# Engine loops written out in a gated routing and expert kernel

### What does this kernel compute?

```python
# attention-like part; hidden = layernorm(x), Wg = Wu = Wd = ctx_2048
expert_ids = minimum(clip(token_ids, 0, 24999) // 6250, 3)
for e in range(4):
    g = silu(einsum('bsd,fd->bsf', hidden, Wg[e]))
    u = einsum('bsd,fd->bsf', hidden, Wu[e])
    y = einsum('bsf,df->bsd', g * u, Wd[e])
    out = where((expert_ids == e)[..., None], y, out)
x = x + tanh(g_xattn[0]) * out

# feed-forward part; h0 = layernorm(x), F2 = 352
gate_probs = softmax(einsum('bd,ed->be', h0.mean(axis=1), gate_W))
topk_vals, topk_idx = top_k(gate_probs, 2)
topk_vals = topk_vals / topk_vals.sum(axis=-1, keepdims=True)
h = gelu(einsum('bsd,bkdf->bksf', h0, W1[topk_idx]) + b1[topk_idx][:, :, None, :])
eo = einsum('bksf,bkfd->bksd', h, W2[topk_idx]) + b2[topk_idx][:, :, None, :]
x = x + tanh(g_ffn[0]) * einsum('bk,bksd->bsd', topk_vals, eo)
```

### What does the change do?

Every hardware loop (`Fori`) becomes a Python loop, so that each iteration has instructions of its own with constant addresses and wait values. The drain at the end of a batch on TensorE goes, and what waited for its count waits for `o_done`, which the last products of the batch raise. The indirect transfers read their row numbers straight from the tables `get_rows` and `put_rows`, without a copy to a small buffer.

```diff
-        primed = (pair_done, o_taken, out_stored, gelu_done, a2_ready)
+        primed = (o_taken, out_stored, gelu_done, a2_ready)
...
+        def wait_pair(engine, b, s):
+            if s == 0:
+                engine.wait_ge(pair_done, b + 1)
+            else:
+                engine.wait_ge(o_done, TT * (b + 1))
...
# SyncE
-            with sp.Fori(0, PREP // RING) as k:
+            for k in range(0, PREP // RING):
...
-                    if not isinstance(b, int):
-
-                        wait_apart(sp, lo_done[s], len(PARTS) * b, waited)
+                    if b > 0:
+                        sp.wait_ge(lo_done[s], len(PARTS) * b)
...
-            with sp.Fori(0, B - 1) as b:
+            for b in range(0, B - 1):
...
# GpSimd
             def gather(j, r):
-                if isinstance(j, int):
-                    rows = get_rows[:, j:j + 1]
-                else:
-                    chain.run(pool.tensor_copy(get_idx[:, r:r + 1], get_rows[:, bass.ds(j, 1)]), apart=True)
-                    rows = get_idx[:, r:r + 1]
                 pool.indirect_dma_start(x_ring[:, r * DS:r * DS + D], None, x_rows,
-                                        bass.IndirectOffsetOnAxis(rows, 0)).then_inc(gathered[r], 16)
+                                        bass.IndirectOffsetOnAxis(get_rows[:, j:j + 1], 0)).then_inc(gathered[r], 16)
...
             def scatter(j, r):
-                chain.run(pool.tensor_copy(put_idx[:, r:r + 1], put_rows[:, bass.ds(j, 1)]))
                 pool.wait_ge(x1_ready, j + 1)
...
-                pool.indirect_dma_start(x1_rows, bass.IndirectOffsetOnAxis(put_idx[:, r:r + 1], 0),
+                pool.indirect_dma_start(x1_rows, bass.IndirectOffsetOnAxis(put_rows[:, j:j + 1], 0),
...
-            with pool.Fori(0, LOOPED // RING) as k:
-                chain.at = steps + k * (STEPS * RING)
+            for k in range(0, LOOPED // RING):
...
# VectorE
-            with dve.Fori(2, PREP) as j:
-                chain.at = steps + (j - 2) * STEPS
+            for j in range(2, PREP):
...
-                wait_primed(dve, pair_done, 2 * b + s)
+                if 2 * b + s > 0:
+                    wait_pair(dve, *divmod(2 * b + s - 1, 2))
...
-            with dve.Fori(0, B - 1) as b:
-                chain.at = steps + b * STEPS_OF_BATCH
+            for b in range(0, B - 1):
                 batch(b, True)
...
# ScalarE
-            with sc.Fori(2, PREP) as j:
+            for j in range(2, PREP):
...
-                if not (isinstance(b, int) and b == 0 and s == 0):
-                    wait_primed(sc, pair_done, 2 * b + s - 1)
+                if b > 0:
+                    wait_pair(sc, b - 1, s)
...
-            with sc.Fori(0, B - 1) as b:
-                warming.at = warm_before + b * WARMED_IN_BATCH
+            for b in range(0, B - 1):
                 batch(b, True)
...
# TensorE
-            with pe.Fori(2, PREP) as j:
+            for j in range(2, PREP):
                 tile_step(j)
...
-                pe.drain().then_inc(pair_done, 1)
-
-            with pe.Fori(0, B - 1) as b:
+
+            for b in range(0, B - 1):
                 batch(b, True)
             batch(B - 1, False)
```

More of the change, by code:

```diff
@@ L199, in flamingo_kernel @@
         get_rows = sb("get_rows", [P, TILES], U32)
-        put_idx = sb("put_idx", [P, RING], U32)
-        get_idx = sb("get_idx", [P, RING], U32)
         gates_in = sb("gates_in", [1, 2])
@@ L396, in _ @@
             gather(RING - 1, RING - 1)
-            STEPS = 3
-            steps = chain.at
-            with pool.Fori(0, LOOPED // RING) as k:
-                chain.at = steps + k * (STEPS * RING)
+            for k in range(0, LOOPED // RING):
                 for r in range(1, RING + 1):
@@ L408, in _ @@
                     gather(j + RING - 1, r - 1)
-            chain.at = steps + LOOPED // RING * (STEPS * RING)
             for j in range(LOOPED + 1, TILES):
@@ L607, in _ @@
             rows_statistics(3)
-            STEPS = 4
-            steps = chain.at
-            with dve.Fori(2, PREP) as j:
-                chain.at = steps + (j - 2) * STEPS
+            for j in range(2, PREP):
                 a_low(j - 1)
@@ L617, in _ @@
                 rows_statistics(j + 2)
-            chain.at = steps + (PREP - 2) * STEPS
             def ffn_normalise(b, ts=range(TT)):
@@ L707, in _ @@
             split_low(0, 0, 2)
-            steps = chain.at
-            STEPS_OF_BATCH = 6 + 2 * FC
             def batch(b, more):
@@ L729, in batch @@
                 finish(b)
-            with dve.Fori(0, B - 1) as b:
-                chain.at = steps + b * STEPS_OF_BATCH
+            for b in range(0, B - 1):
                 batch(b, True)
-            chain.at = steps + (B - 1) * STEPS_OF_BATCH
             batch(B - 1, False)
@@ L869, in batch @@
                         split_high(b + 1, 0, piece)
-            warm_before = warming.at
-            WARMED_IN_BATCH = 3
-            with sc.Fori(0, B - 1) as b:
-                warming.at = warm_before + b * WARMED_IN_BATCH
+            for b in range(0, B - 1):
                 batch(b, True)
-            warming.at = warm_before + (B - 1) * WARMED_IN_BATCH
             batch(B - 1, False)
```

### What did one profiled run look like?

One profiled execution on the slowest core, in us unless ns is written; L12 is line 12 of the kernel. 1 busy time (PEld: TensorE's weight loads), 2 busy tenths in 40 slices (PEclk: granted clock), 3 DMA queues, 4 the chain that ended last, 5 costly groups with the idle time before them and its releaser, 6 DMA issues.

```text
span 309.6 us, 5332 instructions
## 1 busy us (share of the span) xinstructions
PE 285.7 (92%) x1390; PEld 226.1 (73%) x1391; DVE 207.3 (67%) x457; ACT 113.5 (37%) x197; POOL 73.5 (24%) x124
## 2 busy tenths in 40 slices
PE   1968999999998999999798699899998999999995
PEld 1856888878886878878576577678776777877874
DVE  7897687687776896878494555566554764656033
ACT  1772322222322225624471164262552544423010
POOL 4540055455554565522440000000000000000000
PEclk9999999999999999999999599999999999999999
DMA  6931022322263222349104009540194403930003
GB/s 216 366 103 34 0 68 68 101 70 70 82 192 100 68 102 71 84 137 315 45 34 141 32 4 294 212 136 0 43 312 154 136 0 97 277 138 0 0 2 136
DMA packets 21482, 34.34 MB, mean 111 GB/s; under 512 B 1864, under 2 KB 10062, under 8 KB 21468
## 3 DMA queue, kind: packets, MB, share of 16 engines
q1 hardware_dynamic: 18400, 24.16, 24.5%
q0 software_dynamic: 3040, 9.98, 10.0%
q10 hardware_dynamic: 28, 0.02, 0.0%
HBM read 24.97 MB, written 9.19 MB: 110 GB/s over the span
## 4 chain that ended last, share of the span: by engine, by line
PE 61%; issue 11%; DVE 11%; POOL 9%; DMA 4%; ACT 2%; POOLq 1%; DVEq 1%; SPq 0%; ACTq 0%
PE bank L936 17%; PE bank L912 13%; PE bank L914 12%; PE bank L913 12%; POOL x_scratch L381 3%; PE bank L1018 2%; POOL x_ring L380 2%; POOL x_ring L368 2%; PE bank L927 2%; DVE ctx_lo L588 1%; DMA x_scratch<-x_ring,put_idx 1%; DMA x_ring<-in_x,get_rows 1%; PE bank L920 1%; DMA raw_ctx<-x_scratch 1%; DVE x_ring L554 1%
## 5 line engine op out<-in xcount | busy, mean ns | idle before, releaser
L912 PE MATMUL bank<-ctx_lo,w_hi 128*128 (+3 forms) x96 | 38.8, 405 | 4.2 <-issue 2.5
L912 PE MATMUL bank<-w_lo,ctx_hi 128*128 128x512 f32 (+1 forms) x96 | 38.6, 402 | 0.0
L913 PE MATMUL bank<-w_hi,ctx_hi 128*128 128x512 f32 (+1 forms) x96 | 38.0, 395 | 0.0
L914 PE MATMUL bank<-w_hi,ctx_lo 128*128 128x512 f32 (+1 forms) x96 | 37.9, 395 | 0.0
L914 PE MATMUL bank<-ctx_hi,w_lo 128*128 (+3 forms) x96 | 37.8, 394 | 0.0
L913 PE MATMUL bank<-ctx_hi,w_hi 128*128 (+3 forms) x96 | 37.7, 393 | 0.0
L669 DVE TENSOR_SCALAR ctx_hi<-raw_ctx,mix 128x512 fp32r<-128x512 f32 x16 | 7.9, 496 | 33.0 <-ACT raw_ctx L825 32.9
L658 DVE TENSOR_TENSOR w_lo<-w_raw,w_hi 128x512 fp32r<-128x512 f32 (+2 forms) x24 | 27.8, 1174 | 2.7 <-ACT w_hi L817 2.7
L825 ACT ACTIVATE raw_ctx<-bank,b1T 128x512 f32<-128x512 f32 x16 | 11.0, 688 | 44.8 <-PE bank L914 43.1
L758 ACT ACTIVATE a<-bank 128x512 f32<-128x512 f32 x19 | 11.4, 598 | 42.5 <-PE bank L936 40.3
L753 ACT ACTIVATE aT_hi<-bank 128x512 fp32r<-128x512 f32 x18 | 10.8, 598 | 43.6 <-PE bank L927 43.6
(11 more groups left out here) (162 smaller groups left out, 533.6 us busy)
## 6 DMA issues: line engine op xcount, KB each, us to landing
raw_ctx<-x_scratch SPq DMA_DIRECT2D x16, 257.0 KB, 3.1
raw_ctx<-in_ctx SPq DMA_DIRECT2D x4, 1024.0 KB, 8.0
w_raw<-in_L_ffn_W SPq DMA_DIRECT2D x8, 512.0 KB
out<-raw_ctx SPq DMA_DIRECT2D x16, 256.0 KB, 2.1
w_raw<-in_L_ffn_W SPq DMA_DIRECT2D x8, 448.0 KB, 6.0
w_raw<-in_L_ffn_W SPq DMA_DIRECT2D x8, 256.0 KB, 2.9
w_raw<-in_L_ffn_W SPq DMA_DIRECT2D x8, 192.0 KB
x_scratch<-x_ring,put_idx POOLq DMA_INDIRECT x19, 3.2
```

The source lines that it names most:

```text
L912: pe.matmul(dst, s_hi, m_lo, start=first, stop=False)
L913: pe.matmul(dst, s_hi, m_hi, start=False, stop=False)
L914: return pe.matmul(dst, s_lo, m_hi, start=False, stop=last)
```

### How fast was the old version?

| | |
|---|---|
| median of 3 runs | 311.21 us (308.79 to 312.49) |
| span of the profiled execution | 309.6 us |
| TensorE matmul (PE), busy | 285.7 us, 92% of the span |
| VectorE (DVE), busy | 207.3 us, 67% |
| ScalarE (ACT), busy | 113.5 us, 37% |
| GpSimd (POOL), busy | 73.5 us, 24% |
| chain that ended last | PE 61%, issue 11%, DVE 11%, POOL 9%, DMA 4% |
| instruction queues (q8 and q14) | 14 packets, 0.17 MB |

### What happened to the run time?

Faster: a run takes 3.1% less time than it did.

The kernel after takes 301.75 us (median of 4 runs, 301.0 to 303.31) against 311.32 us for the kernel before beside it: the ratio is 0.9692, with a 95% interval of 0.9647 to 0.9736. The profiled execution's span fell from 309.6 to 299.8 us.

What follows compares the result with a forecast made beforehand. The prediction took TensorE, busy for 92% of the span, to bound the kernel. It summed 1.7 us in the tile loop and 2.5 us at the batch ends to 4.2 us, giving 307.0 us, range 303.8 to 309.5.

Steps and rivals of the forecast that it cites:

- the tile loop: TensorE's eight looped tiles: 53.31 us against 51.6, so 1.7 us lost to GpSimd's round, all counted as gain.
- the batch ends: Three batch ends where TensorE waits 1.05, 0.99 and 0.49 us for drain and jump back: 2.5 us counted as gain.
- the wait for the second batch's rows: TensorE's wait near 170 us: said to stay, set by the last scatter, with code there already written out.
- GpSimd stands 1.70 us at its loop's end: Tile loop: GpSimd stands 1.70 us before the inverse root the next normalisation needs; read as its round costing TensorE time.
- only stretches in which TensorE stands still can give time back: Whole kernel: TensorE is busy for 92% of the span, so only its idle stretches were counted as possible gain.
- The way to the other side: Instruction fetch during transfers: two more microseconds of issue per batch and tile group cost about 8 us, giving 315 us.

### Why was the prediction too small?

The prediction was 307.0 us, a gain of 4.2 us: 1.7 in the tile loop and 2.5 at the batch ends. The kernel took 301.75 us, a ratio of 0.9692 or 9.6 us. The direction and both places were right; a third place, the wait for the second batch's rows, was said to give nothing, and the terms of the first two were smaller than what the tile stage and the batch ends gave.

The main cause of the measured outcome is that TensorE stands still less. When both kernels were given dummy products that keep TensorE busy through its wait for the second batch's rows, so that its clock stays up in both (mean granted clock 0.997 to 1.000), the change still made the kernel 0.974 of what it was (0.9644 against 0.990 of the kernel before): 8.1 of the 9.6 us. The profiles before and after, whose spans are 9.8 us apart, place 7.7 us: 3.0 at the batch ends, 2.4 in the tile stage, 1.3 in the wait for the second batch's rows, and 1.0 inside the first three batches. Nearly all of the rest, 2.2 us, is a stretch behind that wait which ran at half clock before and at full clock after. The sum of the prediction put the wait and the clock behind it at nothing, 3.5 us together; what else it missed is 0.7 us in the tile stage, 0.5 at the batch ends and 1.0 inside the batches.

- **The tile loop gains 1.7 us.** Right in size: eight tiles went from 53.31 to 51.63 us. Right in mechanism for the greater part: with GpSimd's part alone written out in the kernel before (310.25 us), eleven tiles became 1.67 us shorter, of the 2.40 us that the whole change takes from them. It needs the other engines' loops as well, for with GpSimd's loop and copies put back into the kernel after (302.62 us), the first eight tiles kept 6.45 us. That fits a round of gather, landing, statistics, root and next gather that costs time only where it exceeds TensorE's tile; no run changed the length of that round alone.
- **GpSimd stands 1.70 us at its loop's end.** Misread as GpSimd's own time. The trace of the kernel before has GpSimd waiting there 1.74 us for VectorE, and VectorE for gathered rows: that gather took 4.7 us to land while the first batch's rows were loaded, and 3.4 us is what its neighbours took. This one tile holds 0.93 of the 1.7 us. In the kernel after with GpSimd's part alone put back, VectorE's statistics waited 1.28 us at this place, and the three tiles there lost 1.4 us. In the kernel after the gather took as long (5.2 us) and the tiles kept 6.45 us, so these three gained a further 0.72 us (20.08 to 19.36), which the sum left out.
- **The batch ends give 2.5 us.** Right in mechanism, undersized. The sum took the idle time that the chain prints as "issue", 1.05, 0.99 and 0.49 us. That time begins at the modelled end of the last matmul. From matmul to matmul the gaps were 1.44, 1.38 and 0.88 us, and back-to-back matmuls start 0.23 us apart, so 1.21 + 1.15 + 0.65 = 3.0 us could go, and went. TensorE's loop and drain put back brought gaps of 1.40, 1.43 and 0.88 us again, and 305.22 us. The two ends with a jump back lose 0.56 and 0.50 us more than the third, which has the same drain and falls out of the loop. The Trainium skill says in "Runtime: NRT & Kernel Launch", section "Instruction fetch mechanics", that a taken branch forces a fetch, and a stall, when its target is not in the part of the program that the engine holds. The trace shows no such fetch here: from 185 to 270 us, where both jumps lie, the instruction queues of the kernel before moved no packet. What the jump's half microsecond consists of stays open.
- **The wait for the second batch's rows stays, because the last scatter sets it and the code there was written out already.** This is the step that failed. The scatter sets only the earliest time at which the rows can be loaded, and the code written out there was that of the tiles; SyncE's loop over the batches, which begins right behind the landing of the last scatter, was not. SyncE had to enter that loop and work out addresses before it issued the load. The load was issued 1.20 us behind the landing before and 0.06 us after, and TensorE's wait fell from 3.93 to 2.61 us. With SyncE's loop alone put back into the kernel after (303.88 us), the load came 1.22 us behind the landing again and the wait grew to 3.63 us; with it alone written out in the kernel before (310.78 us), the load came 0.06 us behind the landing and the wait fell to 2.26 us.
- **The clock was not in the sum.** The prediction began by saying that only stretches in which TensorE stands still can give time back. But behind this wait the granted clock was half (1.2 instead of 2.4 GHz) in the profile of before, and products took 0.43 instead of 0.23 us; that stretch cost 2.17 us more than after. With dummy products through the wait, the kernel before ran at full clock in all six executions and took 0.990 of its time, 3.1 us less (0.3 of them from a shorter batch end, and in its profile 0.4 from an earlier end of the wait). The Trainium skill, "TensorE: Matmul & The Clock Gate", section "What's actually happening", has it that activity releases a throttle which is otherwise on; these runs agree. But a shorter wait does not ensure full clock: half clock followed it too in the kernel before with only SyncE's loop written out (a wait of 2.26 us), in the kernel after with TensorE's loop put back (1.88 us) and in the kernel after with GpSimd's part put back (2.65 us). The change makes it rarer: the mean granted clock was 0.986 to 0.994 in all 17 executions of the kernel before, and of the four of the kernel after one had 0.992 and the others 0.997 to 1.000. What it still costs the kernel after is not settled; filling its wait too gave 0.9644 instead of 0.9692, with intervals that overlap.
- **The products inside a batch.** Left out. In the first three batches they took 0.2 to 0.4 us less each (36.00 against 35.61 us for the second), 1.0 us in all. TensorE's own loop brings back only 0.1 us a batch of it; which engine's loop holds the rest was not isolated.
- **The way to the other side, that longer code must be brought in.** More code was brought in, 0.27 MB by the instruction queues instead of 0.17, but at no cost that shows: each wait of TensorE listed for the kernel after ends with the work of another engine or with a transfer.

### What carries over to other kernels?

When loops are written out, look at every engine that stands between a landing and the next issue, above all the one that only issues transfers: it is never "busy" in a profile, yet its loop entry delayed the load behind one of TensorE's two longest waits by 1.2 us here. Measure a stall from the start of the last instruction to the start of the next, less the usual step, rather than by the idle time that a chain prints. And where TensorE waits for some microseconds, look at the granted clock behind the wait before saying what the wait is worth; filling it with dummy products is a cheap way to price it.

### What was unexpected of the hardware?

The length of TensorE's wait did not tell whether half clock would follow. In the profiles it followed waits of 3.93 us (the kernel before), 4.12 (before with only GpSimd's part written out), 3.63 (after with SyncE's loop put back), 2.65 (after with GpSimd's part put back), 2.26 (before with only SyncE's loop written out) and 1.88 us (after with TensorE's batch loop put back), and not the 2.61 us of the kernel after. So of two waits of nearly the same length, 2.61 and 2.65 us, one was followed by half clock and one was not. With the wait filled to 0.21 us, the kernel after was at full clock behind it in its profile.
